# Four edge passes with 20 of 52 columns looked up on TensorE, 32 gathered by GpSimd, and wider memsets between the gathers

### What is the reference?

```python
# attention layer (two of them; the first has 3 heads of 32, the second 1 of 32)
e = leaky_relu(alpha_s[src] + alpha_d[dst]); m = segment_max(e, dst); p = exp(e - m[dst])
out = segment_sum(h[src] * (p / segment_sum(p, dst)[dst])[:, :, None], dst)

# relation layer (two of them, 8 relations)
msg = sum(where(edge_type == r, x[src] @ W[r], 0) for r in range(8))
agg = segment_sum(msg / max(cnt[dst, edge_type], 1), dst)      # then + x @ root + bias

# typed layer (90 relations)
e = concat([h[src] @ Ws.T, he @ Ws.T, h[dst] @ Ws.T]) @ Wa.T
out = segment_sum(einsum('ei,eio->eo', h[src], W_rel[rel_type]) * e, dst)
```

### What does the change do?

The number of columns that TensorE looks up goes from 16 to 20 of each chunk in the first attention pass, both relation passes and the typed pass; GpSimd gathers 32 instead of 36. In these four passes the memset ahead of each gather is 400 wide instead of 300; the second attention pass keeps 12 and 40 columns and a memset of 300. A relation chunk then has five groups of four columns instead of four. As five is odd, the double-buffered tiles of the relation pass are chosen by the group's number within the turn of two chunks instead of that within the chunk.

```diff
--- before.py
+++ after.py
@@ -46,7 +46,7 @@
 BIG = 1.0e38
 SLOPE = 0.2
 SELU_SCALE, SELU_ALPHA = 1.0507009873554805, 1.6732632423543772
-NPE = 16
+NPE = 20
 JP = J - NPE
 QC = 4
 NQ = NPE // QC
@@ -57,7 +57,8 @@
 SEVENTH = 147.0
 assert all(t * 147 >> 10 == t // 7 for t in range(NT + 1))
 CSPLIT = 8
-PAUSE = 300
+PAUSE = 400
+SHORT_PAUSE = 300
 CROW = EP // CSPLIT
 
 
@@ -695,8 +696,8 @@
 class Pause:
 
 
-    def __init__(self, s, g, name="pause"):
-        self.g, self.cells, self.over = g, s.sb(name, [P, PAUSE]), s.sem(name + "_over")
+    def __init__(self, s, g, width=PAUSE):
+        self.g, self.cells, self.over = g, s.sb("pause", [P, width]), s.sem("pause_over")
 
     def rest(self, pool, n, first=False):
 
@@ -966,7 +967,7 @@
             zero = s.sb("zero", [P, max([NT * t.shape[1] for t in by_edge_z] +
                                         [t.shape[0] * t.shape[1] // P for t in by_source_z])])
             zero_ready, zeroed_whole, zeroed = s.sem("zero_ready"), s.sem("zeroed_whole"), s.sem("zeroed")
-        pause = Pause(s, g)
+        pause = Pause(s, g, SHORT_PAUSE if kinds else PAUSE)
         with nc.Block() as block:
             @block.sync
             def _(sp):
@@ -1658,7 +1659,7 @@
                     if not fresh:
                         dve.wait_ge(found, G - 1)
                     for n in range(NLO):
-                        last = dve.tensor_scalar(low_hot[q % 2][:, n, :], low[k][:, q * QC * P:(q + 1) * QC * P],
+                        last = dve.tensor_scalar(low_hot[(k * NQ + q) % 2][:, n, :], low[k][:, q * QC * P:(q + 1) * QC * P],
                                                  g.low_f[:, n:n + 1], None, ALU.is_equal)
                     last.then_inc(low_built, 1)
 
@@ -1667,14 +1668,14 @@
                         dve.wait_ge(taken, G)
                     dve.wait_ge(found, G + 1)
                     o.step(dve.tensor_tensor(picked[:, :, :, :],
-                                             found_ps[q % 2][:, :, 0:NHI * FD].rearrange("p c (f h) -> p c f h", h=NHI),
+                                             found_ps[(k * NQ + q) % 2][:, :, 0:NHI * FD].rearrange("p c (f h) -> p c f h", h=NHI),
                                              high_hot[k][:, q * QC:(q + 1) * QC, :].unsqueeze(2)
                                              .to_broadcast([P, QC, FD, NHI]), ALU.mult))
 
-                def take(o, G, q, fresh=False):
+                def take(o, G, at, fresh=False):
                     if not fresh:
                         dve.wait_ge(turned, G - 1)
-                    dve.tensor_reduce(h_row[q % 2][:, :].rearrange("p (c f) -> p c f", c=QC),
+                    dve.tensor_reduce(h_row[at % 2][:, :].rearrange("p (c f) -> p c f", c=QC),
                                       picked[:, :, :, :], AX.X, ALU.add)\
                         .then_inc(taken, 1)
 
@@ -1754,7 +1755,7 @@
                         build_low(G + 1, i + 1 if at == 2 * NQ - 1 else i, nk, nq, fresh=begin and at < 1)
                     if not (begin and at < 1):
                         dve.wait_ge(dve_o, o.base + o.n)
-                        take(o, G - 1, q1, fresh=begin and at < 3)
+                        take(o, G - 1, at - 1, fresh=begin and at < 3)
                     if not (begin and at < 3):
                         gather_kinds(o, G - 3, k3, q3)
 
@@ -1771,7 +1772,7 @@
                     pick(o, G - 1, 1, NQ - 1)
                     weigh(o, G - 3, 1, NQ - 3)
                     dve.wait_ge(dve_o, o.base + o.n)
-                    take(o, G - 1, NQ - 1)
+                    take(o, G - 1, 2 * NQ - 1)
                     gather_kinds(o, G - 3, 1, NQ - 3)
                     for n in (2, 1):
                         weigh(o, G - n, 1, NQ - n)
@@ -1805,27 +1806,27 @@
                     for c in range(QC):
                         for n in range(NLO):
                             for part in range(3):
-                                last = pe.matmul(found_ps[q % 2][:, c, 0:NHI * FD],
-                                                 low_hot[q % 2][:, n, c * P:(c + 1) * P], short.column(part, n),
+                                last = pe.matmul(found_ps[at % 2][:, c, 0:NHI * FD],
+                                                 low_hot[at % 2][:, n, c * P:(c + 1) * P], short.column(part, n),
                                                  start=n == 0 and part == 0, stop=n == NLO - 1 and part == 2)
                     last.then_inc(found, 1)
                     if not (begin and at < 1):
-                        turn_rows(G - 1, (q - 1) % NQ, fresh=begin and at < 2)
+                        turn_rows(G - 1, at - 1, fresh=begin and at < 2)
                     if not (begin and at < 2):
-                        apply_kinds(G - 2, (q - 2) % NQ, fresh=begin and at < 3)
-
-                def turn_rows(G, q, fresh=False):
+                        apply_kinds(G - 2, at - 2, fresh=begin and at < 3)
+
+                def turn_rows(G, at, fresh=False):
                     pe.wait_ge(taken, G + 1)
                     if not fresh:
                         pe.wait_ge(copied, G)
                     pe.sem_inc(g.gate, 1)
-                    pe.transpose(turned_ps[0:QC * FD, :], h_row[q % 2][:, :], g.ident[:, :]).then_inc(turned, 1)
-
-                def apply_kinds(G, q, fresh=False):
+                    pe.transpose(turned_ps[0:QC * FD, :], h_row[at % 2][:, :], g.ident[:, :]).then_inc(turned, 1)
+
+                def apply_kinds(G, at, fresh=False):
                     pe.wait_ge(copied, G + 1)
                     if not fresh:
                         pe.wait_ge(weighed, G)
-                    pe.matmul(kinds_ps[:, :, :, :].rearrange("p c f r -> p (c f r)"), h_col[q % 2][:, :],
+                    pe.matmul(kinds_ps[:, :, :, :].rearrange("p c f r -> p (c f r)"), h_col[at % 2][:, :],
                               spread_w[:, :], start=True, stop=True).then_inc(kinds_ready, 1)
 
                 def turn(i, begin=False):
@@ -1841,18 +1842,18 @@
                 turn(0, begin=True)
                 with pe.Fori(1, NCH // 2) as i:
                     turn(i)
-                turn_rows(G_END - 1, NQ - 1)
-                apply_kinds(G_END - 2, NQ - 2)
-                apply_kinds(G_END - 1, NQ - 1)
+                turn_rows(G_END - 1, 2 * NQ - 1)
+                apply_kinds(G_END - 2, 2 * NQ - 2)
+                apply_kinds(G_END - 1, 2 * NQ - 1)
                 pe.matmul(hist, none[:, :], none[:, 0:NT], start=False, stop=True).then_inc(counted, 1)
 
             @block.scalar
             def _(act):
-                def copy_turned(G, q, fresh=False):
+                def copy_turned(G, at, fresh=False):
                     act.wait_ge(turned, G + 1)
                     if not fresh:
                         act.wait_ge(kinds_ready, G - 1)
-                    act.copy(h_col[q % 2][:, :], turned_ps[0:QC * FD, :]).then_inc(copied, 1)
+                    act.copy(h_col[at % 2][:, :], turned_ps[0:QC * FD, :]).then_inc(copied, 1)
 
                 def turn(i, begin=False):
                     for k in range(2):
@@ -1862,13 +1863,13 @@
                         for q in range(NQ):
                             at = k * NQ + q
                             if not (begin and at < 1):
-                                copy_turned(i * (2 * NQ) + at - 1, (q - 1) % NQ, fresh=begin and at < 3)
+                                copy_turned(i * (2 * NQ) + at - 1, at - 1, fresh=begin and at < 3)
                             if q == 2 and not (begin and k == 0):
                                 b.store_chunk(act, acc, i - 1 + k, 1 - k)
                 turn(0, begin=True)
                 with act.Fori(1, NCH // 2) as i:
                     turn(i)
-                copy_turned(G_END - 1, NQ - 1)
+                copy_turned(G_END - 1, 2 * NQ - 1)
                 b.store_chunk(act, acc, NCH // 2 - 1, 1)
                 b.all_stored(act)
                 if first:
@@ -2938,7 +2939,7 @@
             parts = t.sb("parts", [P, NT, 2 * h1])
             project(nc, g, "gat1_p", g.h, FD, w_rows, FD + 2 * h1, table1, (parts, FD),
                     (parts, g.expand["att1"], table1))
-            attention_pass(nc, g, "gat1_e", h1, FD, 16, [g.h[:, :, :], parts[:, :, 0:h1]], table1, g.expand["att1"],
+            attention_pass(nc, g, "gat1_e", h1, FD, 20, [g.h[:, :, :], parts[:, :, 0:h1]], table1, g.expand["att1"],
                            sums1, to_zero=([t for n, t in g.expand.items() if n != "att1"],
                                            [t for ts in g.by_src for t in ts]))
         carry_over(nc, g, "gat1_c", sums1, h1, FD)
@@ -3033,7 +3034,7 @@
             split_operands(nc, g, "typed_x", g.h, h_parts, w, w_parts)
             project(nc, g, "typed_p", h_parts, 8 * FD, w_parts, M + 2, table, (parts, M),
                     (parts, g.expand["typed"], part_d), BF16)
-        typed_attention_pass(nc, g, "typed_e", 16, [g.h[:, :, :], parts[:, :, 0:1]],
```

(1 more changed line is left out.)

### Where does the old version spend its time?

The page is one execution under the profiler, slowest core; times in us unless marked ns, Lnnn a source line. Parts: engine busy times, 40 slices in busy tenths (PEclk is TensorE's granted clock), DMA queues, the critical chain, the costliest instruction groups (busy, mean ns, idle before and its releaser), DMA issues. The chain is left out here.

```text
span 28460.9 us, 506742 instructions
## 1 busy us (share of the span) xinstructions
PE 21274.7 (75%) x178820; PEld 17386.5 (61%) x178820; DVE 18275.4 (64%) x44065; ACT 1500.9 (5%) x3167; POOL 22745.9 (80%) x28244
## 2 busy tenths in 40 slices
PE   0677765888875888857777388889899887287875
PEld 0566652444434666646666288888888887076775
DVE  3677765555555767756666366666666766377775
ACT  0000000000000000000000011111111111100000
POOL 1888886888886888868888658888888888488887
PEclk9988886999986888878888699999999998599998
DMA  4222221111111111111111122232232222522221
GB/s 75 60 59 58 57 60 25 38 37 38 37 37 30 30 30 30 30 28 26 26 26 26 16 37 37 38 39 34 39 38 39 34 39 29 126 51 51 52 52 37
DMA packets 1690036, 1175.71 MB, mean 41 GB/s; under 512 B 1274042, under 2 KB 1532788, under 8 KB 1646932
## 3 DMA queue, kind: packets, MB, share of 16 engines
q0 software_dynamic: 902560, 190.41, 11.5%
q1 hardware_dynamic: 676340, 533.51, 7.3%
q10 hardware_dynamic: 110016, 437.07, 3.9%
HBM read 696.62 MB, written 462.67 MB: 41 GB/s over the span
## 5 line engine op out<-in xcount | busy, mean ns | idle before, releaser
L925 PE MATMUL gat_e_found<-gat_e_parts,gat_e_lowhot 128*128 128x266 bf16 (+1 forms) x36456 | 5745.1, 321 | 1549.3 <-DVE gat_e_rows L894 1390.0
L2078 POOL DMA_INDIRECT bysrc<-sheaf_e_toadd,sheaf_e_torow x3224 | 5180.9, 1607 | 1325.5 <-issue 768.5
L2317 PE MATMUL sheaf_e_found<-sheaf_e_parts,sheaf_e_lowhot 128*128 128x238 bf16 x46872 | 5288.4, 274 | 968.9 <-DVE sheaf_e_lowhot L2129 484.3
L925 PEld LDWEIGHTS gat_e_found<-gat_e_parts,gat_e_lowhot 128*128 128x128 bf16 x36456 | 3639.9, 100 | 3654.0 <-DVE gat_e_rows L894 1433.1
L2317 PEld LDWEIGHTS sheaf_e_found<-sheaf_e_parts,sheaf_e_lowhot 128*128 128x128 bf16 x46872 | 4695.7, 102 | 1407.3 <-issue 585.1
L1000 POOL DMA_INDIRECT gat_e_rows<-att_t,gat_e_index x4712 | 4588.0, 974 | 866.5 <-POOL gat_e_pause L706 772.2
L745 POOL DMA_INDIRECT rgcn_e_rows<-rel_t,rgcn_e_index x4464 | 4333.6, 971 | 806.3 <-POOL rgcn_e_pause L706 726.7
L1808 PEld LDWEIGHTS rgcn_e_found<-rgcn_e_parts,rgcn_e_lowhot 128*128 128x128 bf16 x41664 | 4153.8, 102 | 551.7 <-issue 404.8
L1808 PE MATMUL rgcn_e_found<-rgcn_e_parts,rgcn_e_lowhot 128*128 128x224 bf16 x41664 | 4411.0, 271 | 8.4 <-DVE rgcn_e_lowhot L1661 8.4
L2761 POOL DMA_INDIRECT typed_e_rows<-typed_t,typed_e_index x2232 | 2169.4, 972 | 403.1 <-POOL typed_e_pause L706 363.3
L925 PE MATMUL typed_e_found<-typed_e_parts,typed_e_lowhot 128*128 128x238 bf16 x20832 | 2374.5, 275 | 64.4 <-DVE typed_e_lowhot L869 64.4
(11 more groups left out here) (481 smaller groups left out, 24546.2 us busy)
## 6 DMA issues: line engine op xcount, KB each, us to landing
sheaf_e_allsrc<-src_d ACTq DMA_DIRECT2D x62, 1664.0 KB
sumsatt<-gat_e_sums ACTq DMA_DIRECT2D x62, 1404.0 KB
gat_e_rows<-att_t,gat_e_index POOLq DMA_INDIRECT x4712
typed_t<-typed_p_y SPq DMA_DIRECT2D x98, 765.0 KB
rgcn_e_rows<-rel_t,rgcn_e_index POOLq DMA_INDIRECT x4464
sheaf_e_low<-low_d SPq DMA_DIRECT2D x62, 1152.0 KB
sumsatt<-gat_e_sums ACTq DMA_DIRECT2D x62, 1092.0 KB
rgcn_e_low<-low_d SPq DMA_DIRECT2D x124, 512.0 KB
```

The costliest lines, as they stand in the source:

```text
L925: last = pe.matmul(self.found_ps[n % 2][:, c, 0:self.width * NHI], hot[:, k, col * P:(col + 1) * P], self.table.column(part, k), start=par ...
L2078: pool.indirect_dma_start(g.by_src[k][r], rows(to_row[k][:, j:j + 1]), to_add[k][:, j, 0:FD], None, compute_op=ALU.add).then_inc(summed[k] ...
L2317: last = pe.matmul(found_ps[n % 2][:, c, 0:W * NHI], hot[:, k, col * P:(col + 1) * P], short.column(part, k), start=part == 0 and k == 0, ...
```

### How fast was the old version?

| | |
|---|---|
| time, median of 3 | 28473.72 us (28454.6 to 28477.29) |
| profiled execution, time / span | 28462.57 us / 28460.9 us |
| PE busy | 21274.7 us, 75% of the span |
| DVE busy | 18275.4 us, 64% |
| POOL busy | 22745.9 us, 80% |
| ACT busy | 1500.9 us, 5% |
| mean granted TensorE clock | 0.875 |

### Did it help?

The kernel needs nearly the same time, 0.32% more.

| | before | changed |
|---|---|---|
| time, median of 10 | 28468.43 us (28454.6 to 28479.51) | 28560.71 us (28536.14 to 28583.39) |
| ratio, 95% interval | | 1.0032, 1.0022 to 1.0042 |
| span of the profiled execution | 28460.9 us | 28528.5 us |
| PE / DVE / POOL busy | 21274.7 / 18275.4 / 22745.9 us | 23150.1 / 20039.9 / 22134.7 us |
| mean granted TensorE clock | 0.875 | 0.915 |

What follows compares the result with a forecast made beforehand. GpSimd was taken to bound the four passes before, TensorE most of them after, at nearly the old period. -2.8 us a chunk times 62 gave -170 us, less some 50 us for stalls: 28350 us, range 28050 to 28680 us.

Steps and rivals of the forecast that it cites:

- what the change doesn't touch stays as it was: Rest of the kernel: the sum covers only the four changed passes and gives no term to any other, the sheaf pass included.
- GpSimd paces the four passes before, and that four gathers less free them: Four changed passes: GpSimd needs 54.9 us a chunk before; with four gathers fewer 52.2 us, 2.7 us less.
- The forecast of that pass: First attention pass: TensorE needs 41.3 + 9.8 = 51 us a chunk, so GpSimd's 52.2 us stays the bound; -2.4 us.
- A group of four more columns costs TensorE 9 to 10 us, so it becomes the bound at nearly the old period: Relation and typed passes: the added group takes TensorE 9.1 to 10.1 us, making chunks of 55.3, 52.9 and 55.1 us.
- the forecast of 170 us: Four changed passes: differences of -2.4, +0.7, -1.5 and +0.4 us a chunk sum to -2.8, times 62 chunks -170 us.
- allowed for with 50 us: Stalls at chunk starts: some 50 us taken back from the gain of 170 us.
- The typed pass, +0.4 us a chunk: Typed pass: 384 matmuls take 45.0 us, 96 more add 10.1, so TensorE needs 55.1 us; the chunk grows 0.4 us.
- The memset: GpSimd in the four passes: the wider memset takes 0.10 us longer, 0.12 if the whole 0.372 us scaled with width.
- The way it might have ended slower: VectorE's chunk preparation stalls TensorE, clock stays 0.87; chunks grow 1 to 3 us, kernel near 28750 us; slower overall 0.27.

### Why was the prediction wrong?

**The main cause.** The kernel got 0.32% slower mainly because the change made TensorE's program longer, and that cost time where its loops jump back from the end of a turn (two chunks) to the start, above all in the sheaf pass, the edge pass between the relation and the typed pass, which the change doesn't touch. The sheaf pass's loop starts 2100 instructions further on, 8 x 256 + 52. A stop of TensorE behind the first 31 lookups of a turn, in 19 of 28 turns and 0.7 us in the mean, moved to behind the first 5, where it comes in every turn and takes 5.0 us. The sheaf turn went from 248.5 to 254.8 us and that stretch of the kernel from 8872.5 to 9035.2 us, +163 us. It was shown both ways: 52 idle instructions (semaphore increments) ahead of that loop in the kernel before gave 254.3 us a turn and a kernel 0.47% slower with nothing else changed; 40 of them in the changed kernel gave 250.4 us and took it from 0.32% above to 0.14% below the kernel before. Without this one effect the change is a small gain. The stop isn't all of it: of the 6.3 us a turn, 3.7 us are there when the first 168 lookups end (25.64 us behind the last matmul of the turn before, now 29.35 us); the rest comes later in the turn, and no run says from what.

The sheaf pass isn't the only loss. The typed pass lost 193 us, about 55 us of it at 24 of its own 30 jumps; against both stand 267 us gained in the stretches of the attention and relation passes.

**That what the change doesn't touch stays as it was.** The prediction summed the four passes that the change touches and left the rest of the kernel at zero, without a reason. This step failed, by +163 us in the sheaf pass, and it turned the sign: 120 us less was forecast and 92 us more was measured.

**That GpSimd paces the four passes before, and that four gathers less free them.** Right. GpSimd's waits for buffers appeared (50 us of 1000 in the first relation layer) where there were none, and none of the four is paced by it now. For the first attention pass that is against the prediction, which kept GpSimd as the bound there at 52.2 us a chunk: it waits 30 us of 1000 for VectorE, and memsets of 128x300 instead of 128x400 shortened a turn only from 106.8 to 106.4 us. The forecast of that pass came near the measured turn by another way than the one given.

**A group of four more columns costs TensorE 9 to 10 us, so it becomes the bound at nearly the old period.** Near for the first relation layer, not for the second nor for the typed pass. The differences a chunk of the first attention pass, the two relation layers and the typed pass were forecast as -2.4, +0.7, -1.5 and +0.4 us; the turns of the traces give -1.8, +0.4, -3.6 and +2.9 us. The second relation layer gained more than forecast as TensorE, never idle for long, was granted a clock of 0.99 where the window used for the sum had 0.93. Misses of both signs nearly cancel: for the mid-pass turns the sum is -2.1 us a chunk, 130 us in all, near the forecast of 170 us. What starts and ends of the passes took back (55 to 70 us, by the stretches between the passes' first and last memsets) was allowed for with 50 us.

**The typed pass, +0.4 us a chunk.** This is the mis-sized term: +2.9 us was measured, and 3598 to 3791 us for the pass to its end. With it alone put back to 16 columns and the narrow memset the kernel took 28325.25 us, 0.42% less than the kernel before on that chip. Of the 193 us, 24 of its 30 jumps back account for 55 us (measured by writing the loop out five turns at a time), the wider memset for 50 us, and the two together for 103 us; the remaining 90 us are the six other jumps and work and waiting of the fifth group, not split further. The sum had the period of the pass's first turns, 45.0 us for 384 matmuls, and added 96 more as if nothing else grew: the loop's body, 1561 instructions before, is now 1951 and is fetched again at every turn, and the record of the jump went from 0.215 to 4.4 us. The Trainium skill, "Advanced Engine Details and Errata", the section on the ISA cache, gives TensorE 128 KB in lines of 16 KB, 256 instructions. The packets of 16 KB and the shift of 52 past a multiple of 256 agree with that line; but bodies of 107 to 122 KB, smaller than the 128 KB it states, were fetched anew here, and the largest that wasn't has 98 KB.

**The memset.** Its own length was priced, 0.10 us more against 0.085 us measured, and its effect on VectorE wasn't: the one-hot rows went from 0.461 to 0.480 us in the typed pass, and with memsets of 128x300 and nothing else changed the kernel was 0.45% faster. With the bound moved to TensorE and VectorE, no run here shows anything that the wider memset buys. The way from the slower one-hots to the kernel's time is argued: the turns of the typed and the second relation pass fell with the narrow memset (115.4 to 113.8 us and 101.9 to 100.6 us), but those of the first relation pass rose (109.6 to 110.9 us).

**The way it might have ended slower.** The prediction named a stall of TensorE at each chunk's preparation with the clock at 0.87. The clock rose instead, to 0.95 in the first relation layer and 0.99 in the typed pass. Slower came by another way.

### What carries over to other kernels?

When a change lengthens a loop's program, look whether instruction packets show in the DMA view of mid-pass and how long the record of the jump back is, before and after; count a few microseconds a turn if the body no longer stays loaded (2.3 us for each jump of the typed pass here), and more if the loop starts a few instructions ahead of the place where a new block of instructions begins, as the two shifts of the sheaf loop suggest. When a stage that wasn't touched changes its time by a few per cent with the same work in it, shift its program by some idle instructions before any other theory is tried. Spacers on an engine that no longer paces should be shortened first, since they may still slow a neighbour.

### What did the runs show of the hardware?

- TensorE's loops with bodies up to 1561 instructions (98 KB) ran without instruction packets of 16 KB and with a jump of 0.21 us; bodies from 1711 instructions (107 KB) on had 16 KB packets every turn and jumps of 3.7 to 5.3 us.
- In a loop that is fetched anew, the place of its start counts: 52 instructions further on, the same sheaf loop took 254.3 instead of 248.5 us a turn; the stop of TensorE moved by the same 52 instructions, and a shift of 2100, 8 x 256 + 52, put it at the same place.
- The jump and the stop behind it trade with each other: with the stop of 5 us the sheaf loop's jump took 4.2 to 4.3 us, with a short one or none 5.2 us.
- In the changed kernel's typed pass a 128x400 memset on GpSimd took 0.460 us and one of 128x300 0.384 us, and VectorE's 128x512 one-hot beside them 0.480 and 0.451 us.
